# Two stages per layer, run one after the other, become one software pipeline over both layers (32 iterations)

## The chip, the cores and the metric

One program on one core of a Trainium2 chip. The core has five engines that run their own instruction streams in order and meet at semaphores: TensorE (PE, with its weight loads shown as PEld), VectorE (DVE), ScalarE (ACT), GpSimd (POOL) and SyncE (SP, which here only issues DMAs). The metric is the device time of one execution in microseconds (us), as a median of the runs.

## The reference, cut to what matters

The model runs eight sublayers over x of 128 sequences x 64 tokens x 128 channels. The change touches the last one, two layers of local attention with a gated feed-forward:

```
for l in range(2):
    h = shift_token(x)                 # right half of the channels comes from the token before
    q, k, v = split(h @ wqkv[l])       # 8 heads of 64
    q = l2norm(q) * q_scale; k = l2norm(k) * k_scale
    q, k = rotary_xpos(q, k)           # q*cos*scale + rotate_half(q)*sin*scale, k with 1/scale
    x = x + (softmax(causal(8 q k^T)) @ v) @ wo[l]
    h = layernorm(shift_token(x)) * lg + lb
    a, g = split(h @ w1[l] + b1[l])    # 341 columns each
    x = x + (a * gelu(g)) @ w2[l] + b2[l]
```

The window of 64 is the length of a sequence, so attention is within a sequence, and two sequences fill a tile of 128 rows. All matmuls are float32. The rest of the kernel (the first six sublayers and the decoder layer) is the same before and after.

## The kernel before

The 8192 rows are 64 tiles of 128 rows, in 16 groups of T = 4 tiles; the residual Y (and the entry X) stay in SBUF. `run_stage` runs one stage after the other, each with its own buffers, semaphores and weight loads, and clears the semaphores at its end. Behind `small_attentions` and `decoder_layer` come four stages: `window_attention(0)`, `gated_ffn(0, False)`, `window_attention(1)`, `gated_ffn(1, True)`.

`window_attention` is a pipeline over tiles. In step n, PE does queries and keys of tile n+7 (L2005, `queries_and_keys`), scores of tile n+1 (a bf16 matmul that writes the causal mask, L1964, and 16 products on 64x64 quarters of the array, L1972), values of tile n+5 (L1993), transposed probabilities of n-2 (L2014), the output projection of n-3 (L2046), probabilities times values of n-2 (L2033) and the transposed heads of n+2 (L2022). Once per group it transposes the shifted rows (L218) and does a matmul with a shift matrix (L2079). Each role owns its PSUM bank for the whole stage: QK has banks 0 and 1, QKT 2 and 3, V, SC, PTP and AV one each, and the projection, the shifted rows and the transposed rows reuse V's bank. DVE multiplies queries and keys by two tables (L1897, L1902), sums the squares (L1878) and does the softmax around ScalarE's Exp. The root of l2norm is eleven small DVE instructions per group (`inverse_root_step`, L1845 to L1854): a floor, a seed by integer arithmetic on the float's bits and three Newton steps. POOL adds the two products (L1831), multiplies by the root (L1826) and divides by the softmax sum (L1815).

`gated_ffn` is a pipeline over groups. SP shifts Y into `hs` by three DMAs per group, two groups ahead (L2139, L2142); DVE takes the statistics (L194, L198); POOL the rstd (L203, L205); ACT the normalised rows (L2229); PE transposes them (L218), multiplies by w1 (L2242), DVE gates with ACT's Gelu (L2211, L2175), PE multiplies by w2 (L2262), and DVE adds (L2194). The last stage adds the entry X on POOL (L2165) and stores.

The order of work on every engine is the order written in the `step` functions; nothing schedules it. The loops are partly hardware loops (`Fori`).

Of the kernel before, what the change touches and what calls it, by code (L numbers as in the profile page):

```python
# [81 lines left out]
def transformer_program(nc, x, ctxT, mask1T, mask2T, weights, out):  # L82
    ctx = ExitStack()
    with ctx:
# [1636 lines left out]
        NEWTON = 11  # L1721

        def window_attention(lyr):

            wa = {n: sem("wa_" + n) for n in (
                "tab", "sh", "shr", "shl", "hTp", "hT", "qk", "pv", "sq", "va", "n2", "rot", "sum", "nw", "qkn", "qkTp", "qkT",
                "sc", "mx", "sub", "exp", "den", "rden", "pn", "pTp", "pT", "av", "o", "y", "Y")}
            lanes = range(LANES)
            pre = f"F3_{lyr}_"
            with ExitStack() as c:  # L1730
                def sb(n, shape, dt=F32):
                    return c.enter_context(nc.sbuf_tensor(f"wa{lyr}_{n}", shape, dt))
                wqkv = sb("wqkv", [P, 3 * INNER])
                wo = sb("wo", [P, 4, D])
                shift = sb("shift", [P, P])
                rope = sb("rope", [P, 4 * HEAD_DIM])
                tab = sb("tab", [P, 4, HEAD_DIM])
                own_tab = sb("own_tab", [P, 2, HEADS, HEAD_DIM])
                other_tab = sb("other_tab", [P, 2, HEADS, HEAD_DIM])
                hs = sb("hs", [P, T, D])  # L1740
                sq = [sb(f"sq{l}", [P, 2 * INNER]) for l in lanes]
                qk = [sb(f"qk{l}", [P, T, 2 * INNER]) for l in lanes]
                tb = [sb(f"tb{l}", [P, 2 * INNER]) for l in lanes]
                va = [sb(f"va{l}", [P, T, INNER]) for l in lanes]
                ss = [sb(f"ss{l}", [P, T, 2 * HEADS]) for l in lanes]
                y_ = [sb(f"y{l}", [P, T * 2 * HEADS]) for l in lanes]
                t_ = [sb(f"t{l}", [P, T * 2 * HEADS]) for l in lanes]
                qkT = [sb(f"qkT{l}", [P, 8, P]) for l in lanes]
                pr = [t[:, :, :].rearrange("p t c -> p (t c)").rearrange("p (n k) -> p n k", k=SEQ) for t in h]
                pT = sb("pT", [P, 4, P])  # L1750
                mx, den = sb("mx", [P, 8]), sb("den", [P, 8])
                rden = [sb(f"rden{l}", [P, 8]) for l in lanes]
                oT = [sb(f"oT{l}", [P, 4, P]) for l in lanes]
                with nc.Block() as block:
                    @block.sync
                    def _(sp):
                        load(sp, wqkv[:, :], pre + "wqkv")
                        load(sp, wo[:, :, :].rearrange("p a b -> p (a b)"), pre + "wo")
                        load(sp, shift[:, :], "shift")
                        load(sp, rope[:, :], "rope")  # L1760
                        load(sp, tab[:, :, :].rearrange("p a b -> p (a b)"), pre + "scales")
                        sp.wait_ge(loaded, loads[0])
                with nc.Block() as block:
                    @block.vector
                    def _(dve):
                        flat = tab[:, :, :].rearrange("p a b -> p (a b)")
                        nc.vector.tensor_tensor(flat, flat, rope[:, :], ALU.mult).then_inc(wa["tab"], 1)
                        dve.wait_ge(wa["tab"], 1)
                        for a, wide in ((0, own_tab), (2, other_tab)):
                            op = nc.vector.tensor_copy(wide[:, :, :, :], tab[:, a:a + 2, :].unsqueeze(2).to_broadcast(  # L1770
                                [P, 2, HEADS, HEAD_DIM]))
                        op.then_inc(wa["tab"], 1)
                        dve.wait_ge(wa["tab"], 2)

                UNITS = 2 * T
                AHEAD = 7
                VALUES_AHEAD = 5  # L1780
# [4 lines left out]
                def uv(i, k):  # L1785

                    return UNITS * i + (k + 1)

                def halves(bank0, bank1):
                    return [bank[:, 0:4 * SEQ].rearrange("p (c q) -> p c q", c=4) for bank in (bank0, bank1)]  # L1790

                outputs = halves(AV, PTP)

                def tile_row(t, i, k):
                    return t[:, bass.ds(UNITS * i + k, 1), :].rearrange("p a c -> p (a c)")

                with nc.Block() as block:
                    @block.gpsimd
                    def _(pool):
                        def step(i, n):
                            g = n // T
                            if n % T == T - 1 and group_exists(i, g + 3):
                                if group_exists(i, g + 2):
                                    hold(pool, "pool", wa["hTp"], gv(i, g + 2))
                                nc.gpsimd.tensor_copy(hs[:, :, 0:D // 2], group_rows(Y, i, g + 3)[:, :, 0:D // 2]
                                                      ).then_inc(wa["shl"], 1)  # L1810
                            k = n - 1
                            if tile_exists(i, k):
                                hold(pool, "pool", wa["rden"], uv(i, k))
                                p = pr[k % 4]
                                nc.gpsimd.tensor_tensor(p, p, rden[k % 2][:, :].unsqueeze(2).to_broadcast([P, 8, SEQ]),  # L1815
                                                        ALU.mult).then_inc(wa["pn"], 1)
                            k = n + 2
                            if tile_exists(i, k):
                                m = k // T

                                hold(pool, "pool", wa["nw"], 2 * NEWTON * i + NEWTON * (m + 1))
                                hold(pool, "pool", wa["sum"], uv(i, k))
                                q = qk[m % 2][:, k % T, :].rearrange("p (n d) -> p n d", d=HEAD_DIM)
                                r = y_[m % 2][:, 2 * HEADS * (k % T):2 * HEADS * (k % T + 1)].unsqueeze(2).to_broadcast(
                                    [P, 2 * HEADS, HEAD_DIM])
                                nc.gpsimd.tensor_tensor(q, q, r, ALU.mult).then_inc(wa["qkn"], 1)  # L1826
                            k = n + AHEAD - 1
                            if tile_exists(i, k):
                                hold(pool, "pool", wa["rot"], uv(i, k))
                                q = qk[k // T % 2][:, k % T, :]  # L1830
# [127 lines left out]
                    def _(pe):  # L1958
# [37 lines left out]
                        def queries_and_keys(i, n):  # L1996
                            k = n + AHEAD
                            t = k % T
                            if t == 0:
                                pe.wait_ge(wa["hT"], gv(i, k // T))  # L2000
# [381 lines left out]
```

## Time and profile before

| | |
|---|---|
| median of 3 runs | 2659.22 us (2658.6 to 2660.7) |
| profiled execution | 2658.96 us, span 2657.2 us |
| PE busy | 87% of the span |
| DVE, ACT, POOL busy | 74%, 61%, 50% |
| mean granted TensorE clock | 0.97 |
| share of the four last stages | from 1192 us to the end of the span |

The span runs from the first to the last instruction of the profiled execution; the execution is 1.8 us longer than its span. Busy shares are averages over stages with different limits, so each stage is read by itself.

### The profile page before, as it was taken

What the parts mean: (1) busy time and instruction counts of PE and PEld (TensorE: products, weight loads), DVE (VectorE), ACT (ScalarE), POOL (GpSimd) and SP (SyncE); (2) the same over time, 40 slices, a digit from 0 to 9 for tenths busy, and PEclk for the clock granted to TensorE, in tenths of its full rate; (3) what the DMA queues carried; (4) which work ended last, traced back from release to release, by engine and by line L of the source; (5) the groups of instructions that cost most, each with busy time, mean ns of one, the idle gap of its engine ahead of it and who ended that gap; (6) DMA issues with size and microseconds to landing.
All of it is one profiled execution on the core that took longest, in us unless ns stands there. A gap on an engine that the chain in (4) does not pass through costs nothing. (4 is left out here: it accounts for less than half of the span.)

```text
span 2657.2 us, 77152 instructions
## 1 busy us (share of the span) xinstructions
PE 2316.4 (87%) x29773; PEld 1628.9 (61%) x29773; DVE 1963.7 (74%) x4950; ACT 1627.9 (61%) x3044; POOL 1339.2 (50%) x1338
## 2 busy tenths in 40 slices
PE   3888899999999699966899999969868999999699
PEld 2666677777777477742566666646525666666465
DVE  4899988889888557765888888734458888887344
ACT  2888888888888467742555555544335555555443
POOL 4677643333433157764666666621046666666321
PEclk9999999999999899987999999989989999999899
DMA  3000110100000000000000000011100000000121
GB/s 118 18 19 18 34 34 27 34 18 19 18 15 14 9 22 18 22 12 10 2 1 0 0 0 0 2 26 31 28 9 1 1 0 0 0 1 2 25 63 48
DMA packets 58932, 47.91 MB, mean 18 GB/s; under 512 B 36000, under 2 KB 45344, under 8 KB 58400
## 3 DMA queue, kind: packets, MB, share of 16 engines
q1 hardware_dynamic: 58656, 44.10, 6.0%
q8 instruction: 189, 3.10, 0.5%
q14 instruction: 87, 0.71, 0.1%
HBM read 31.57 MB, written 4.19 MB: 13 GB/s over the span
## 5 line engine op out<-in xcount | busy, mean ns | idle before, releaser
L1831 POOL TENSOR_TENSOR wa_qk<-wa_qk,wa_tb 128x1024 f32<-128x1024 f32 x128 | 302.2, 2361 | 50.1 <-DVE wa_tb L1902 49.7
L2005 PE MATMUL PS<-wa_wqkv,hT 128*128 128x512 f32 x512 | 263.9, 641 | 70.4 <-ACT hT L1949 35.6
L1826 POOL TENSOR_TENSOR wa_qk<-wa_qk,wa_y 128x1024 f32<-128x1024 f32 x128 | 243.6, 1903 | 158.9 <-DVE wa_y L1854 158.9
L683 DVE TENSOR_REDUCE sa_nmx<-PS 128x16 f32<-128x1024 f32 x192 | 228.4, 1217 | 31.1 <-PE PS L1026 30.5
L1815 POOL TENSOR_TENSOR h<-h,wa_rden 128x512 f32<-128x512 f32 x128 | 133.6, 1044 | 223.9 <-DVE wa_rden L1888 223.9
L1897 DVE TENSOR_TENSOR wa_qk<-PS,wa_own_tab 128x1024 f32<-128x1024 f32 x128 | 156.7, 1224 | 83.4 <-ACT wa_sq L1927 80.0
L1927 ACT ACTIVATE wa_sq<-PS 128x1024 f32<-128x1024 f32 x128 | 131.0, 1023 | 126.4 <-PE PS L2005 126.4
L1063 PE MATMUL PS<-ident,Y 128*128 128x128 f32 x1536 | 200.0, 279 | 3.2 <-ACT Y L896 2.6
L854 ACT ACTIVATE Y<-PS 128x1024 f32<-128x1024 f32 x192 | 187.3, 1019 | 14.2 <-PE PS L1063 13.7
L1941 ACT ACTIVATE wa_oT<-PS 128x256 f32<-128x256 f32 x256 | 84.4, 381 | 173.5 <-PE PS L2033 173.5
L2005 PEld LDWEIGHTS PS<-wa_wqkv,hT 128*128 128x128 f32 x512 | 94.2, 200 | 156.8 <-issue 125.1
L1063 PEld LDWEIGHTS PS<-ident,Y 128*128 128x128 f32 x1536 | 171.1, 143 | 25.5 <-issue 19.0
L2242 PE MATMUL PS<-hT,gf_w 128*128 128x512 f32 (+1 forms) x384 | 180.8, 611 | 2.7 <-ACT hT L2220 1.9
L1972 PEld LDWEIGHTS PS<-wa_qkT 64*64 64x64 f32 x4096 | 130.9, 136 | 75.1 <-issue 75.1
L1931 ACT ACTIVATE wa_va<-PS 128x512 f32<-128x512 f32 x128 | 76.4, 597 | 162.3 <-PE PS L1993 162.3
L2046 PE MATMUL PS<-wa_wo,wa_oT 128*128 128x128 f32 x1024 | 146.8, 286 | 29.8 <-ACT wa_va L1931 28.0
L552 POOL TENSOR_SCALAR ve<-mv 128x4 f32<-128x4 f32 x96 | 18.5, 193 | 290.9 <-DVE mv L640 286.8
L2046 PEld LDWEIGHTS PS<-wa_wo,wa_oT 128*128 128x128 f32 x1024 | 123.9, 191 | 56.6 <-ACT wa_va L1931 54.7
L1945 ACT ACTIVATE wa_qkT<-PS 128x1024 f32<-128x1024 f32 x128 | 131.0, 1023 | 43.2 <-PE PS L2022 43.2
L1902 DVE TENSOR_TENSOR wa_tb<-PS,wa_other_tab 128x1024 f32<-128x1024 f32 x128 | 155.5, 1215 | 0.0
L1878 DVE TENSOR_REDUCE wa_ss<-wa_sq 128x16 f32<-128x1024 f32 x128 | 154.7, 1209 | 0.0
L698 DVE TENSOR_TENSOR Y<-PS,sa_nmx 128x1024 f32<-128x1024 f32 x128 | 151.9, 1207 | 0.6
(306 smaller groups left out, 5959.4 us busy)
## 6 DMA issues: line engine op xcount, KB each, us to landing
sa_cg<-ctx_t SPq DMA_DIRECT2D x48, 256.0 KB, 3.0
sa_mraw<-mask_batch_t SPq DMA_DIRECT2D x32, 128.0 KB, 2.8
dl_cg<-ctx_t SPq DMA_DIRECT2D x16, 256.0 KB, 2.7
gf_hs<-Y SPq DMA_DIRECT2D x32, 128.0 KB
y_rows<-gf_xo SPq DMA_DIRECT2D x16, 256.0 KB, 2.3
gf_hs<-Y SPq DMA_DIRECT2D x64, 63.0 KB
wa_wqkv<-weights SPq DMA_DIRECT2D x2, 768.0 KB, 4.2
early<-weights SPq DMA_DIRECT2D x1, 1365.0 KB, 5.9
```

The source lines that it names most:

```text
L683: nc.vector.tensor_reduce(nmx[u][:, :, :].rearrange("p r n -> p (r n)"), SC[u].rearrange("p (n k) -> p n k", k=SEQ), op=ALU.max, axis=AX, ...
L698: nc.vector.tensor_tensor(pr[u].rearrange("p (n k) -> p n k", k=SEQ), SC[u].rearrange("p (n k) -> p n k", k=SEQ), nmx[u][:, :, :].rearrang ...
L854: nc.scalar.activation(dst, src, ACT.Copy).then_inc(at[done], 1)
L1063: op = nc.tensor.transpose(PTP[u][:, k * P:(k + 1) * P], pr[u][:, k * P:(k + 1) * P], ident[:, :])
L1826: nc.gpsimd.tensor_tensor(q, q, r, ALU.mult).then_inc(wa["qkn"], 1)
L1831: nc.gpsimd.tensor_tensor(q, q, tb[k % 2][:, :], ALU.add).then_inc(wa["sum"], 1)
L1878: nc.vector.tensor_reduce(ss[k // T % 2][:, k % T, :], sq[k % 2][:, :].rearrange("p (n d) -> p n d", d=HEAD_DIM), op=ALU.add, axis=AX).the ...
L1897: nc.vector.tensor_tensor(qk[k // T % 2][:, k % T, :].rearrange("p (n d) -> p n d", d=HEAD_DIM), src, heads(own_tab[:, :, :, :]), ALU.mult)
L1902: nc.vector.tensor_tensor(tb[k % 2][:, :].rearrange("p (n s d) -> p n s d", s=2, d=hd), swapped, heads(other_tab[:, :, :, :]).rearrange("p ...
L2005: op = nc.tensor.matmul(QK[:, j * INNER:(j + 1) * INNER], hT[k // T % 2][:, t * P:(t + 1) * P], wqkv[:, j * INNER:(j + 1) * INNER], start= ...
L2046: op = nc.tensor.matmul(V[:, 0:D], oT[k % 2][:, c_, :], wo[:, c_, :], start=(c_ == 0), stop=(c_ == 3))
L2242: op = nc.tensor.matmul(PS[0:n, pair(m, k) + j, :], w1[:, j * HID + at:j * HID + at + n], hT[m % 2][:, :], start=True, stop=True)
```

## The change

`window_attention` and `gated_ffn` go, and one stage `local_layers` takes their place. It counts 32 groups (TOTAL, 16 per layer), and step n works on five groups at once: the shift and transposed rows of group n, the rotations of n-1, the attention of n-2, the first part of the feed-forward of n-3, and its end with the sum into Y of n-4 (stored in step n-5). Layer 1 follows layer 0 without a break, since group 16 needs only group 0's result. All steps are written out (no hardware loops).

- PSUM banks belong to no role any more: each product names the bank that is free at its place in the step, and `after_last` waits for the last reader of what was there.
- The token shift of the attention goes from PE, POOL and ACT to three DMAs by SP (`shift`), as it was in the feed-forward (`shift_ffn`).
- The root: POOL takes the floor (`floor`), ACT takes Ln and Exp with scale -0.5 (`logarithms`, `seeds`), DVE does one Newton step (`refine_root`) in place of three.
- The feed-forward's normalised rows go from four ACT instructions to four on POOL (`normalise_rows`), and DVE's small product for their bias (L2199) goes.
- The weights of both layers are loaded at the start of the stage.

```diff
-                QK = PS[:, 0:2, :].rearrange("p b c -> p (b c)")
-                QKT = PS[:, 2:4, :].rearrange("p b c -> p (b c)")
-                V, SC, PTP, AV = (PS[:, b, :] for b in range(4, 8))
+                QK = [PS[:, b:b + 2, :].rearrange("p b c -> p (b c)") for b in (2, 0, 4, 0)]
+                QKT = [PS[:, b:b + 2, :].rearrange("p b c -> p (b c)") for b in (6, 4, 6, 0)]
+                SC = [PS[:, b, :].rearrange("p (n k) -> p n k", k=SEQ) for b in (3, 5, 4, 6)]
+                PTP = [PS[:, b, :] for b in (6, 3, 6, 7)]
+                V = [PS[:, b, :] for b in (6, 4, 2, 3)]
...
+                        def shifted(dst, m, done):
+                            y, right = rows(Y, m), slice(D // 2, D)
+                            sp.dma_start(dst[:, :, 0:D // 2], y[:, :, 0:D // 2]).then_inc(done, 16)
+                            for b in range(2):
+                                first, last = SEQ * b, SEQ * (b + 1) - 1
+                                sp.dma_start(dst[first + 1:last + 1, :, right], y[first:last, :, right]).then_inc(done, 16)
...
+                        def shift_ffn(m):
+                            after(sp, "Y", m, T - 1)
+                            after(sp, "nm", m - 1)
+                            after(sp, "bn", m - 1)
+                            shifted(fs, m, lo_fs)
...
+                        def normalise_rows(m):
+                            after(pool, "rs", m)
+                            after(pool, "hT2", m - 1)
...
+                                op = nc.gpsimd.tensor_scalar(nh[:, t, :], fs[:, t, :], mv[l][:, t, 0:1], rstd[l][:, t:t + 1],
+                                                             ALU.subtract, ALU.mult)
+                            op.then_inc(at["nm"], 1)
...
+                        def refine_root(m):
+                            s, y = ss[m % 2][:, :, :].rearrange("p t n -> p (t n)"), root[m % 2][:, :]
+                            after(dve, "seed", m)
+                            nc.vector.scalar_tensor_tensor(tmp[:, :], y, -0.5, y, ALU.mult, ALU.mult).then_inc(at["rt1"], 1)
...
+                        def statistics(m):
+                            dve.wait_ge(lo_fs, 48 * (m + 1))
+                            for t in range(T):
+                                op = nc.vector.bn_stats(st[m % 2][:, t, :], fs[:, t, :])
...
+                        def logarithms(m):
+                            after(act, "fl", m)
+                            after(act, "kn", m - 2, T - 1)
+                            nc.scalar.activation(root[m % 2][:, :], ss[m % 2][:, :, :].rearrange("p t n -> p (t n)"), ACT.Ln
+                                                 ).then_inc(at["ln"], 1)
+
+                        def seeds(m):
+                            after(act, "ln", m)
+                            nc.scalar.activation(root[m % 2][:, :], root[m % 2][:, :], ACT.Exp, scale=-0.5).then_inc(at["seed"], 1)
...
+                        def transpose_ffn(m):
+                            after(pe, "nm", m)
+                            after_last(pe, m, (("sb", 0, -1), ("Y", 0, 0)))
+                            transposes(HT2, nh).then_inc(at["hT2"], 1)
...
-        for lyr in range(DEPTH):
-            run_stage(lambda: window_attention(lyr))
-            run_stage(lambda: gated_ffn(lyr, lyr == DEPTH - 1))
+        run_stage(local_layers)
```

How PE's instructions stood in the middle of an attention stage, for one tile: queries and keys, mask and scores, values, transposed probabilities, output projection, probabilities times values, transposed heads.

```order
L2005 MATMUL PS<-wa_wqkv,hT 128x512 x2
L1964 MATMUL PS<-causal_bf,ident_bf 128x512
L1972 MATMUL PS<-wa_qkT 64x64 x16
L1993 MATMUL PS<-wa_wqkv,hT 128x512
L2014 MATMUL PS<-ident,h 128x128 x4
L2046 MATMUL PS<-wa_wo,wa_oT 128x128 x4
L2033 MATMUL PS<-wa_pT,wa_va 64x64 x16
L2022 MATMUL PS<-ident,wa_qk 128x128 x8
```

PE in the middle of a step of the change, from the scores of the third tile (L2318, L2324) over the feed-forward's transposed rows (L218 from `hT`), its w1 products (L2386, L2398) and w2 products (L2407) to the first transposed probabilities (L2336) and the next group's rows (L218 from `lo_hs`).

```order
L2324 MATMUL PS<-lo_qkT 64x64 x16
L218 MATMUL PS<-ident,hT 128x128 x4
L2318 MATMUL PS<-causal_bf,ident_bf 128x512
L2324 MATMUL PS<-lo_qkT 64x64 x16
L2386 MATMUL PS<-hT,lo_w 128x512 x2
L2386 MATMUL PS<-hT,lo_w 85x512
L2277 MATMUL PS<-lo_wqkv,hT 128x512 x2
L2407 MATMUL PS<-lo_w,lo_uT 128x128 x12
L2398 MATMUL PS<-hT,lo_w 128x512
L2336 MATMUL PS<-ident,h 128x128 x4
L218 MATMUL PS<-ident,lo_hs 128x128 x4
```

The same kinds of products stand there, and those of the feed-forward, which had a stage of their own, now lie between the attention's.

ACT at the end of an attention group before: the shift's copy, Exp, squares, values, probabilities.

```order
L1945 ACTIVATE wa_qkT<-PS 128x1024
L1949 ACTIVATE hT<-PS 128x512
L1921 ACTIVATE h<-h 128x512
L1927 ACTIVATE wa_sq<-PS 128x1024
L1931 ACTIVATE wa_va<-PS 128x512
```

ACT at the end of a step of the change (L2136 transposed rows, L2170 probabilities, L2149 Ln, L2154 Exp, L2183 the attended values, L2144 the squares of the next group's first tile).

```order
L2136 ACTIVATE hT1<-PS 128x512
L2170 ACTIVATE lo_pT1<-PS 128x512
L2149 ACT_TABLE_LOAD
L2149 ACTIVATE lo_root0<-lo_ss0 128x64
L2154 ACT_TABLE_LOAD
L2154 ACTIVATE lo_root0<-lo_root0 128x64
L2183 ACTIVATE lo_oT0<-PS 128x4x64 x2
L2183 ACTIVATE lo_oT1<-PS 128x4x64 x2
L2144 ACTIVATE lo_sq0<-PS 128x1024
```

Two table loads stand around Ln, and a third stands in each step ahead of the three Gelus (L2198); before, a stage had one at most.

DVE at the start of a step of the change: the last sum of the attention of n-3 (L2029), rotation and squares of n-1 (L1978, L1996, L1987), statistics of the shifted rows of n-3 (L2034, L2041), then the softmax of n-2 (L2010, L2015).

```order
L2029 TENSOR_TENSOR Y<-PS,Y 128x128
L1978 TENSOR_TENSOR lo_qk<-PS,lo_own_tab 128x1024
L1996 TENSOR_REDUCE lo_ss<-lo_sq 128x16
L2034 BN_STATS st<-lo_fs 128x6 x4
L2041 BN_AGGR mv<-st 128x2 x4
L1987 TENSOR_TENSOR lo_tb<-PS,lo_other_tab 128x1024
L2010 TENSOR_REDUCE lo_mx<-PS 128x8
L2015 TENSOR_TENSOR h<-PS,lo_mx 128x512
```

The statistics wait for DMAs that start only after the first row, and the softmax stands behind them; in the stage before, the shifted rows were issued two groups ahead.

## Rows read from the trace of the kernel before

**Rows 1.** The page, busy time of each engine

```profile
PE 2316.4 (87%) x29773; PEld 1628.9 (61%) x29773; DVE 1963.7 (74%) x4950; ACT 1627.9 (61%) x3044; POOL 1339.2 (50%) x1338
```

**Rows 2.** Busy time by stretch, one per stage: span, then busy us (instructions)

```profile
core 0: us, PE busy (x) PEld busy (x) DVE busy (x) ACT busy (x) POOL busy (x), PEclk, DMA share, GB/s
1195.00:1770.00 575.00, 500.24 (x5920) 333.81 (x5920) 425.26 (x691) 290.29 (x480) 342.83 (x214) 0.97 0.01 3
1770.00:1935.00 165.00, 141.28 (x647) 85.06 (x647) 68.23 (x211) 69.14 (x131) 19.60 (x33) 0.92 0.14 34
1935.00:2500.00 565.00, 497.35 (x5914) 332.44 (x5914) 423.91 (x688) 290.56 (x479) 342.36 (x213) 0.98 0.01 2
2500.00:2657.00 157.00, 138.33 (x640) 83.47 (x640) 69.23 (x208) 68.31 (x129) 39.21 (x48) 0.95 0.21 54
```

**Rows 3.** Timeline of ACT, the transposed rows of the first and seventh group

```profile
1422.83 0.59 ACT L1949 ACTIVATE hT<-PS 128x512 f32<-128x512 f32 x1
...
1618.59 0.59 ACT L1949 ACTIVATE hT<-PS 128x512 f32<-128x512 f32 x1
```

**Rows 4.** Timeline of PE, one tile of attention (start, us, idle before)

```profile
1565.72 0.60 PE L2014 MATMUL PS<-ident,h 128*128 128x128 f32 x4
1566.57 1.16 PE L2046 MATMUL PS<-wa_wo,wa_oT 128*128 128x128 f32 x8 [0.25 <-ACT wa_va L1931]
1567.65 0.69 PE L2033 MATMUL PS<-wa_pT,wa_va 64*64 64x64 f32 x32
1568.28 1.09 PE L2022 MATMUL PS<-ident,wa_qk 128*128 128x128 f32 x8
...
1572.32 1.12 PE L1993 MATMUL PS<-wa_wqkv,hT 128*128 128x512 f32 x2
1573.28 0.60 PE L2014 MATMUL PS<-ident,h 128*128 128x128 f32 x4
```

**Rows 5.** Timeline of PE, the change of group

```profile
1584.76 0.60 PE L218 MATMUL PS<-ident,wa_hs 128*128 128x128 f32 x4
1586.71 1.96 PE L2005 MATMUL PS<-wa_wqkv,hT 128*128 128x512 f32 x4 [1.35 <-ACT hT L1949]
```

**Rows 6.** The chain that ended last, one group of feed-forward

```profile
2575.97 0.44 PE PS L218 x4
2576.41 2.68 PE PS L2262 x24
2579.09 5.37 PE PS L2242 x12
```

**Rows 7.** Busy time by stretch: steady attention, steady feed-forward (columns of rows 2)

```profile
1600.00:1665.00 65.00, 60.67 (x741) 41.08 (x741) 52.77 (x87) 36.18 (x60) 42.67 (x27) 1.00 0.00 0
...
2530.00:2615.00 85.00, 85.00 (x401) 51.56 (x400) 40.88 (x130) 41.55 (x81) 24.53 (x30) 1.00 0.24 62
```

**Rows 8.** Groups by line, of the whole span: one DVE and one POOL instruction

```profile
L1897 DVE TENSOR_TENSOR wa_qk<-PS,wa_own_tab 128x1024 f32<-128x1024 f32 x128 | 156.7, 1224 | 83.4 <-ACT wa_sq L1927 80.0
L601 POOL TENSOR_SCALAR h<-X,mv,rstd 128x128 f32<-128x128 f32 x64 | 50.2, 795 | 1.8
```

**Rows 9.** Timeline, from the shift's first DMA issue to the rstd

```profile
2501.18 0.68 SPq L2139 DMA_DIRECT2D gf_hs<-Y  x1
...
2505.25 0.87 DVE L194 BATCH_NORM_STATS2 st<-gf_hs 128x6 f32<-128x128 f32 x4 [9.14 <-DMA gf_hs<-Y]
...
2507.12 1.02 POOL L205 TENSOR_TENSOR rstd<-ve,mhalf 128x4 f32<-128x4 f32 x1
```

**Rows 10.** Timeline of ACT around a table load

```profile
2513.48 1.65 ACT L2229 ACTIVATE h<-gf_hs,gf_nb,rstd 128x128 f32<-128x128 f32 x4 [0.42 <-DVE gf_nb L2199]
...
2515.14 1.28 ACT L2211 ACT_TABLE_LOAD   x1
...
2516.68 0.69 ACT L2211 ACTIVATE gf_gl<-PS,columns 128x512 f32<-128x512 f32 x1 [0.25 <-PE PS L2242]
```

**Rows 11.** Timeline, start of the first attention stage: weights, first squares

```profile
1192.46 0.33 SPq L128 DMA_DIRECT2D wa_wqkv<-weights  x1
...
1208.18 1.02 ACT L1927 ACTIVATE wa_sq<-PS 128x1024 f32<-128x1024 f32 x1 [3.87 <-PE PS L2005]
```

**Rows 12.** The chain that ended last, its last piece

```profile
2653.11 0.69 DVE gf_xo L2194
```

More of the change, by code:

```diff
@@ L1756, in _, with weights_of @@
                     def _(sp):
[L1757 to L1763, printed above, removed]
+                        def weights_of(dst, name, event, l):
+                            a, cols = OFFSET[name]
+                            sp.dma_start(dst, weights[:, a:a + cols]).then_inc(fetched[l][event], 16)
@@ L1955, in _, with copy_hT, squares @@
-                        run_steps(act, UNITS, step)
+                        def copy_hT(m):
+                            after(act, "hT", m)
+                            for event in ("QK", "V"):
+                                after(act, event, m - 2, T - 1)
+                            nc.scalar.activation(hT1[m % 2][:, :], HT, ACT.Copy).then_inc(at["hTc"], 1)
+                        def squares(t, m):
+                            k = T * m + t
+                            after(act, "QK", m, t)
+                            after_tile(act, "n2", k - SQ_RING)
+                            if k < SQ_RING:
+                                act.wait_ge(ready["tab"], 2)
+                            nc.scalar.activation(sq[k % SQ_RING][:, :], QK[t], ACT.Square).then_inc(at["sq"], 1)
@@ new lines, in values @@
+                        def values(t, m):
+                            after(pe, "hTc", m)
+                            weights_here(m, "wqkv", 16)
+                            after_last(pe, m, (
+                                (("Y", 1, 1),),
+                                (("Y", 2, 1), ("ot", 2, 0)),
+                                (("ot", 0, -1), ("FX", 0, 3)),
+                                (("PTc", 1, 0),),)[t])
+                            nc.tensor.matmul(V[t], hT1[m % 2][:, t * P:(t + 1) * P], wqkv[layer(m)][:, 2 * INNER:3 * INNER],
+                                             start=True, stop=True).then_inc(at["V"], 1)
@@ new lines, in scores @@
+                        def scores(t, m):
+                            after(pe, "Tc", m, t)
+                            after_last(pe, m, (
+                                (("ot", 0, -1), ("Y", 0, 1)),
+                                (("Tc", 1, 0),),
+                                (("Tc", 1, 0),),
+                                (("Tc", 2, 0),),)[t])
+                            q = qkT[t % 2]
+                            nc.tensor.matmul(SC[t], ident_bf[:, :], causal_bf[:, :].unsqueeze(1).to_broadcast([P, 8, SEQ]),
@@ new lines, in project_ffn @@
+                        def project_ffn(m):
+                            after(pe, "u", m, NHC - 1)
+                            after_last(pe, m, (("u", 2, 0),))
+                            for t in range(T):
+                                for k, (_, n) in enumerate(HID_CHUNKS):
+                                    n += k == NHC - 1
+                                    op = nc.tensor.matmul(OP[:, t * P:(t + 1) * P], uT[k][0:n, t * P:(t + 1) * P],
+                                                          w2[layer(m)][0:n, k, :], start=(k == 0), stop=(k == NHC - 1))
+                            op.then_inc(at["O"], 1)
@@ L2271, in transformer_program @@
+                        for n in range(TOTAL + 6):
+                            step(n)
         stages = [
```

1020 lines of the change are left out of this document (564 added, 456 removed).

## The prediction

> **What bounds the kernel now.** I read the page's busy shares first: PE is the busiest engine of the span [rows 1], but a share over the span mixes stages. So I cut the span into stages [rows 2]. The four stages that the change replaces begin with the first weight load at 1192.46 [rows 11] and end with the span at 2657.2: 1464.7 us. In each, PE is the busiest, by 138 of 157 us up to 500 of 575.
>
> Then one period of each kind of stage. Attention: seven copies of transposed rows, six groups apart, stand 195.76 us apart [rows 3], so 32.63 us a group. Feed-forward: 0.44 + 2.68 + 5.37 = 8.49 us a group [rows 6], and PE is busy in all 85 of 85 us [rows 7]: it is bound by PE, nothing else.
>
> Attention is almost bound by PE. A tile takes 1573.28 - 1565.72 = 7.56 us [rows 4]. Four transposes occupy PE for 0.44 [rows 6], so the projection could start at 1566.16; it starts at 1566.57, since V's bank is still to be read by ACT. That wait of 0.41 comes each tile, and 7.15 us are PE's own work. (The view itself counts only 0.25 as idle, as it models a matmul's end; this would make 7.31.) At the change of group PE has a second wait, of 1.35 us in the view, for ACT's copy through the same bank [rows 5]. Both are waits on V's bank, not on an engine that is short of time.
>
> So the steady parts are 32 x (32.63 + 8.49) = 1315.8 us, and the other 149 us are four times filling and emptying a pipeline, with weight loads between.
>
> **The change, part by part.**
>
> *PE's work per iteration.* Four tiles at 7.15, the transposed rows 0.44 (say 0.45), the feed-forward 8.49: 37.5 us. The shift matmul goes, and it is in none of these terms. With 7.31 a tile it would be 38.2.
>
> *The other engines.* A window of 65 us is 1.99 groups, one of 85 is 10.0 feed-forward groups [rows 7]. DVE: 52.77/1.99 + 40.88/10.0 = 30.6 us, less eight of the eleven root instructions. ACT: 36.18/1.99 + 41.55/10.0 = 22.3, plus three table loads of 1.28 [rows 10], less the four normalising instructions (1.65, rows 10): 24.5, plus two small ones. POOL: 42.67/1.99 + 24.53/10.0 = 23.9, plus four normalising instructions of 0.795 [rows 8]: 27.1. None comes near 37.5. PE stays the bound, and what ACT and POOL gain in work costs nothing by itself; it costs only where a product waits behind it.
>
> *The waits for V's bank* (0.41 a tile, 1.35 a group) go, as no bank is bound to a role; they are not in the 37.5.
>
> *The moved step with the longest way* is the feed-forward's shift. Before it was issued two groups ahead; now it starts when DVE has added the last tile's attention, in the same step that needs it. From first issue to landed and read is 2505.25 - 2501.18 = 4.07 us, and to the end of the rstd 2507.12 + 1.02 - 2501.18 = 6.96 [rows 9]. With about 0.6 ahead (PE's last projection to the sum in Y, my estimate) and four POOL instructions of 0.795, `nm` comes 10.7 us after the step's start. PE has by then in front of `transpose_ffn`: four transposed heads (1569.21 - 1568.28 = 0.93 each), two values (0.96 each, both rows 4), three scores and one w1 product. Queries, keys and scores are 1572.32 - 1569.21 = 3.11 [rows 4]; a w1 product of one chunk is 5.37/6 = 0.9 [rows 6], so two of them for queries and keys are 1.8, and scores are 1.3. Sum 3.7 + 1.9 + 3.9 + 0.9 = 10.4. The two are even, to 0.3 us. DVE stands still at `statistics` until the landing, with the softmax of the current group queued behind it, but the score of the fourth tile and the queries of n-1 that wait for that softmax come after 10.4 too. If the landing is later by some time, PE waits that time in each iteration; if sooner, nothing.
>
> *Root by Ln and Exp.* Floor, two loads (2.56), two small activations and three DVE instructions, some 5 us, begin once the squares of the fourth tile are summed. In a step PE then still has three projections, six products of queries and keys, and values, over 10 us, and POOL's first multiplication is needed only in the next step. I price it at nothing. What stands behind the loads on ACT is the copy of the last two attended values, which the last two projections need; they have about 1 us to spare. Uncovered it would cost up to 2.56 us per iteration.
>
> I take 0.5 us per iteration of waits for all this (lower bound nothing, upper about 2.5): 30 full steps, 15 us.
>
> *Filling.* Before, it took 15.7 us from the first weight load to the first squares [rows 11]; now a shift by DMA (4.07, rows 9) stands there as well, but the same weights are fetched beside it. Then DVE works off three instructions of 1.22 [rows 8] for each of four tiles, 14.7, as there is no other work, and then the root, 5. Less what overlaps: 33 us to the first transposed heads. PE does 12 us of its work in it (six queries and keys, one value, two transposed rows). Once, not four times.
>
> *Uneven steps* (the second to fourth and the last ones lack PE work that covers the handovers): 8 us, my estimate, between 0 and 20.
>
> *Emptying.* After the last projection: shift, statistics, rstd and normalisation 10.7, then transposes, ACT's copy, w1, three Gelus, gating, w2: about 24 us, in which PE does the 8.5 us that are in its sum: 16 us idle. Then the sum into the output begins at 2653.11 in the kernel before, and the span ends 4.1 later [rows 12]; I put 3.4 behind that sum.
>
> *The sum.* 1192.5 + 33 + (32 x 37.5 - 12 = 1188) + 15 + 8 + 16 + 3.4 = 2456. The profiled execution of before took 1.8 us more than its span and stands 0.3 us below the median of the runs, so the forecast is 2458. The new stage is then 1263 us in place of 1465. Half of the 201 us is the four fillings that become one, half the period (41.1 to 38.0).
>
> **The rivals.**
>
> *Handovers set the period.* The row that counts is the landing of the shift. Nothing else is on the queue, which speaks against; 4.07 us was seen with two groups' issues in a row [rows 9], and the exact way through 35 products in a step is long. With 2 us of waits per iteration and 7.31 a tile: 15 us become 60, 20 more for PE's own work: 2523; with one of the two around 2500.
>
> *A table load costs more than its row.* In the trace the load begins at 2515.14, right as the instruction before it ends (2515.13), and takes 1.28; the Gelu starts 0.26 after it, released by PE [rows 10]. So there is at most 0.26 of anything else around it. Were each of the three followed by as much again, the attended values would be late by 2.6 less the 1 us of slack: 1.6 x 31 = 50, 2508. The Trainium skill (Scalar Engine: Activation LUTs, "What ACT_TABLE_LOAD costs") states this: a drain of 1.38 us with each load, 2.66 in all. The row contradicts it here. The same page says that one set holds exp and ln, so that Ln then Exp would need one load; the program has two.
>
> *The other side: slower than before.* DVE waits at `statistics` for the landing, and PE cannot go past `transpose_ffn`, so a late landing is a toll on every iteration. It decides from (2659 - 2458)/30 = 6.7 us more per iteration, a landing 10.8 us after the first issue in place of 4.07. Only a queue that delays the small packets would do that. The one row for it [rows 9] is against it.
>
> *Less than forecast.* No waits at all and even steps: 2458 - 15 - 8 = 2435; a few us less if filling is shorter.
>
> **How the numbers follow.** The forecast (PE bound, 2430 to 2490) 0.62; handovers, 2490 to 2530, 0.22; table loads, 2508, 0.05; below 2430 0.05; slower than before 0.05; no change 0.01. The predicted time is 2458. The range of 8 in 10 is 2428 to 2520. A change within 0.2% (5.3 us) is about what a measurement of this kernel cannot tell from none: faster 0.94, same 0.01, slower 0.05.
>
> **What would show it.** In the windows of the new stage: PE busy over 95%, at a granted clock of 1.00. From one group's transposed rows to the next: 37.5 to 38.5 us. In the groups by line: PE idle ahead of `transpose_ffn` under 0.5 us a time, and a DVE idle of about 2 us ahead of the statistics, released by a DMA. ACT: 96 table loads in all, 1.28 us each, nothing behind them. First transposed heads some 33 us after the stage's start. I am wrong if PE's idle time is over 2 us per iteration, or if PE's own work takes more than 38 us because the mixed order drains the array more often than the ordered one.

## The result, and the profile after

The change takes 2423.89 us in the median (2420.17 to 2425.19, 4 runs) against 2659.18: ratio 0.911, 95% interval 0.910 to 0.913. The forecast was 2458 with a range of 2428 to 2520. The direction and the mechanism (PE stays the bound, its waits go) held, but the time lies 4 us below the range and 34 us below the forecast.

The page of the kernel after: span, busy time of each engine, and two of its 40-slice lines.

```profile
span 2421.3 us, 75303 instructions
...
PE 2230.8 (92%) x29709; PEld 1601.8 (66%) x29709; DVE 1867.7 (77%) x4662; ACT 1696.3 (70%) x3040; POOL 1440.2 (59%) x1459
...
PE   3888899999999977999489999999999999999997
...
PEclk7999999999999998999799999999999999999998
```

A slice is 60.5 us. From slice 21 on there is one stage, where [rows 2] showed four: slice 21 (the end of its filling) has an 8, slices 22 to 39 have nines, and the last one (its emptying) a 7.

Busy time by stretch after (columns as in rows 2): 500 us in the middle of the new stage.

```profile
1300.00:1800.00 500.00, 498.41 (x5516) 340.17 (x5515) 373.83 (x632) 333.31 (x516) 346.27 (x256) 1.00 0.07 15
```

PE is busy 99.7% of the time, where steady attention had 60.67 of 65 us [rows 7]. The other engines are at 67 to 75%: in these 500 us PE's work sets the pace.

The timeline of ACT after, transposed rows of four groups in a row, and the last:

```profile
1502.08 0.59 ACT L2136 ACTIVATE hT<-PS 128x512 f32<-128x512 f32 x1
1538.96 0.59 ACT L2136 ACTIVATE hT<-PS 128x512 f32<-128x512 f32 x1
1575.86 0.59 ACT L2136 ACTIVATE hT<-PS 128x512 f32<-128x512 f32 x1
1612.75 0.59 ACT L2136 ACTIVATE hT<-PS 128x512 f32<-128x512 f32 x1
...
2315.10 0.59 ACT L2136 ACTIVATE hT<-PS 128x512 f32<-128x512 f32 x1
```

The period is 36.89 us, for attention and feed-forward of one group; [rows 3] and [rows 6] gave 32.63 + 8.49 = 41.12. Nineteen groups from 1612.75 to 2315.10 take 36.97 each: nearly all take 36.88 to 36.92, and a few hold a wait (37.24 and 37.90 are the longest of these nineteen).

What PE waited for between the first transposed heads and the end of the last attention (the chain of waits: total, times, longest):

```profile
PE PS L218 <- POOL hT L1918: 4.1, 6, 1.1
PE PS L2306 <- POOL lo_qk L1897: 1.1, 1, 1.1
PE PS L2277 <- issue: 0.6, 1, 0.6
PE PS L2358 <- ACT lo_pT L2170: 0.5, 1, 0.5
PE PS L2306 <- DVE lo_tb L1987: 0.2, 1, 0.2
```

6.5 us in 1162. Both waits on V's bank [rows 4, 5] are gone, and the longest way of the forecast, `nm`, is the only one that comes up more than once.

The 4.2 us per group can be read off the rows. The waits that went are 4 x 0.41 [rows 4] and, at the change of group, 1586.71 - 1584.76 - 0.44 = 1.51 [rows 5]: 3.15 in all. The matmul with the shift matrix went as well, 0.43 from start to start in the kernel before:

```profile
1576.77 0.60 PE L2079 MATMUL PS<-Y,wa_shift 128*128 x2
1577.20 1.88 PE L2005 MATMUL PS<-wa_wqkv,hT 128*128 128x512 f32 x4
```

What is left, 0.66, is PE's own remaining work, which became shorter; the part on the prediction comes back to it. No run takes apart how much of the rest each piece of the change brought (banks, order, the shift by DMA, the steps written out without hardware loops).

### The profile page after: what moved, and what is told of

Its sections match the earlier page's. It is cut to its first block and busy times, and to the rows that moved or that the text cites. A ratio compares the mean times of both kernels' runs of the same rounds, so it can differ in the third digit from the quotient of the medians.

```text
span 2421.3 us, 75303 instructions
## 1 busy us (share of the span) xinstructions
PE 2230.8 (92%) x29709; PEld 1601.8 (66%) x29709; DVE 1867.7 (77%) x4662; ACT 1696.3 (70%) x3040; POOL 1440.2 (59%) x1459
## 5 line engine op out<-in xcount | busy, mean ns | idle before, releaser
L1883 POOL TENSOR_TENSOR lo_qk<-lo_qk,lo_tb 128x1024 f32<-128x1024 f32 x128 | 301.7, 2358 | 30.4 <-DVE lo_tb L1987 27.8
L2277 PE MATMUL PS<-lo_wqkv,hT 128*128 128x512 f32 x512 | 246.4, 605 | 7.1 <-DVE lo_tb L1987 2.9
L683 DVE TENSOR_REDUCE sa_nmx<-PS 128x16 f32<-128x1024 f32 x192 | 228.4, 1217 | 31.3 <-PE PS L1026 30.9
L1897 POOL TENSOR_TENSOR lo_qk<-lo_qk,lo_root 128x1024 f32<-128x1024 f32 x128 | 239.5, 1903 | 21.5 <-DVE lo_root L2006 21.5
L1901 POOL TENSOR_TENSOR h<-h,lo_rden 128x512 f32<-128x512 f32 x128 | 133.5, 1043 | 159.2 <-DVE lo_rden L2025 159.1
L2144 ACT ACTIVATE lo_sq<-PS 128x1024 f32<-128x1024 f32 x128 | 131.0, 1024 | 122.8 <-PE PS L2277 112.5
L854 ACT ACTIVATE Y<-PS 128x1024 f32<-128x1024 f32 x192 | 187.3, 1019 | 12.6 <-PE PS L1063 12.2
L2324 PEld LDWEIGHTS PS<-lo_qkT 64*64 64x64 f32 x4096 | 129.4, 134 | 50.1 <-issue 50.1
L1978 DVE TENSOR_TENSOR lo_qk<-PS,lo_own_tab 128x1024 f32<-128x1024 f32 x128 | 155.4, 1214 | 1.2 <-ACT lo_sq L2144 1.2
L1987 DVE TENSOR_TENSOR lo_tb<-PS,lo_other_tab 128x1024 f32<-128x1024 f32 x128 | 154.8, 1209 | 0.0
L1996 DVE TENSOR_REDUCE lo_ss<-lo_sq 128x16 f32<-128x1024 f32 x128 | 150.9, 1199 | 0.6 <-ACT lo_sq L2144 0.6
L2324 PE MATMUL PS<-lo_qkT 64*64 64x64 f32 x4096 | 146.9, 221 | 0.0
L2372 PE MATMUL PS<-lo_wo,lo_oT 128*128 128x128 f32 x1024 | 138.0, 278 | 0.0
```

What stands on the lines that cost most here:

```text
L683: nc.vector.tensor_reduce(nmx[u][:, :, :].rearrange("p r n -> p (r n)"), SC[u].rearrange("p (n k) -> p n k", k=SEQ), op=ALU.max, axis=AX, ...
L854: nc.scalar.activation(dst, src, ACT.Copy).then_inc(at[done], 1)
L1883: nc.gpsimd.tensor_tensor(q, q, tb[k % TB_RING][:, :], ALU.add).then_inc(at["sm"], 1)
L1897: nc.gpsimd.tensor_tensor(q, q, r, ALU.mult).then_inc(at["kn"], 1)
L1978: nc.vector.tensor_tensor(qk[k % QK_RING][:, :].rearrange("p (n d) -> p n d", d=HEAD_DIM), QK[t].rearrange("p (n d) -> p n d", d=HEAD_DIM) ...
L1987: nc.vector.tensor_tensor(tb[k % TB_RING][:, :].rearrange("p (n s d) -> p n s d", s=2, d=hd), swapped, heads(other_tab[layer(m)]).rearrang ...
```

## The experiments

Executions differ by some us in the part ahead of the new stage, which no experiment touches. So beside the medians I give the stage's own length in the profile, from the last rows that the decoder layer writes (L1480) to the end of the span: 1466.3 us before, 1231.0 after.

**How much slack does the way to `nm` have?** The changed kernel with four more normalisations ahead of the four that count:

```diff
                             for t in range(T):
+                                nc.gpsimd.tensor_scalar(spare[:, t, :], fs[:, t, :], mv[l][:, t, 0:1], rstd[l][:, t:t + 1],
+                                                        ALU.subtract, ALU.mult)
+                            for t in range(T):
```

> The changed kernel, with four more row normalisations on GpSimd (into a buffer that nobody reads) ahead of the four that the feed-forward's transposes wait for: nm comes 3.1 us later in each step. Theory A (the way sum in Y, shift by DMA, statistics, rstd, normalise is covered by TensorE's work to about 0.1 us): TensorE waits 2.9 to 3.1 us in each of 32 steps, 92 to 100 us more than the changed kernel's 2424, so 2516 to 2524. Theory B (the way has slack, and the period is TensorE's work with room to spare): under 1 us per step, 2424 to 2456.

Measured: 2579.61 us (2578.19 to 2582.52), 156 more than the change, ratio to before 0.971 [0.969, 0.972]. There is no slack, but both theories had the price too low. The timeline of PE and a stretch of the same run show why (idle time before an instruction in brackets; the second to last figures of the stretch are granted clock, DMA share and GB/s):

```profile
1474.23 1.11 PE L218 MATMUL PS<-ident,hT 128*128 128x128 f32 x4 [4.05 <-POOL hT L1922]
1475.14 0.63 PE L2322 MATMUL PS<-causal_bf,ident_bf 128*128 128x512 bf16 x1
1475.70 1.97 PE L2328 MATMUL PS<-lo_qkT 64*64 64x64 f32 x32
...
1474.20:1484.00 9.80, 9.77 (x58) 6.08 (x59) 3.73 (x6) 5.89 (x8) 6.65 (x4) 0.74 0.01 2
```

PE waits 3.0 to 4.1 us, in place of nothing, and then the four transposes take 1.11 us and 32 score instructions 1.97, which took 0.66 and 1.15 in the kernel without the delay: the granted clock is 0.74 in this stretch, so for half of it PE ran at 1.2 GHz. The period is 42.0 us in the mean of 28 (41.4 to 44.0), 5.0 more than the change's 36.99: 3.2 of waiting and some 1.9 of slower work behind it.

**Is PE the bound in every step?**

```diff
+                            transposes(HT, hs)
                             transposes(HT, hs).then_inc(at["hT"], 1)
```

> The changed kernel, with the four transposes of the next group's rows done twice: 0.44 us more work for TensorE per step, nothing else changed. Theory A (TensorE is the bound in every step): the whole 0.44 x 32 = 14 us comes on top, 2438, period 37.33 in place of 36.89. Theory B (a loop over several engines sets the period and TensorE has gaps to spare): under 4 us, 2424 to 2428.

Measured: 2434.56 us (2432.09 to 2437.09), 10.7 more; the period is 37.34, which is 0.45 more, and the stage is 1243.2 us long, 12.2 more. Theory A: what PE is given, it needs in full in each step. The total is 2 to 3 us short of the 14 forecast; in the profiles the filling to the first transposed heads is 1.7 us shorter (34.7 against 36.4 behind the decoder's last rows).

**Does the root's new form matter?** Integer seed and three Newton steps on VectorE, at the place of `refine_root`; Ln and Exp and their loads gone:

```diff
+                            nc.vector.tensor_scalar(y.bitcast(I32), s.bitcast(I32), -0.5, RSQRT_SEED, ALU.mult, ALU.add
+                                                    ).then_inc(nw, 1)
+                            for k in range(3):
...
-                                logarithms(n - 1)
-                                seeds(n - 1)
```

> The changed kernel, with the root as before the change: seed by integer arithmetic and three Newton steps on VectorE, in the place of the one step; ScalarE's Ln and Exp and their two table loads are gone, one Exp load per step stays. Theory A (the root lies in TensorE's shade in either form): period 36.9 as before, filling shorter or longer by under 2 us, 2422 to 2428. Theory B (the seeds on ScalarE were worth something in the pipeline): seven more small VectorE instructions with their waits, some 2.5 us, show in the period: up to 2424 + 75 = 2499.

Measured: 2426.38 us (2423.15 to 2429.02), 2.5 more, with ranges that overlap; period 36.89 as in the change. The stage is 4.3 us longer, of which one wait for the first multiplied heads (2.8) and one for a sum in Y (1.2) are visible. The two forms of the root give the same period, with the two loads around Ln or without them: Theory A, within its 2422 to 2428.

**What is a seam between stages worth?** The new stage once per layer (TOTAL = GROUPS, layer given by the caller):

```diff
-        run_stage(local_layers)
+        for lyr in range(DEPTH):
+            run_stage(lambda: local_layers(lyr))
```

> The changed kernel as two stages of 16 steps' groups, one for each layer: the pipeline is emptied and filled once more. In the changed kernel the filling has 22 us in which TensorE does none of its share (34 less 12), the emptying 24 (32.5 less 8.5), and a stage's end and the loads about 2. Theory A (this is what a seam costs): 44 to 50 us more than 2424, 2468 to 2474. Theory B (a seam is cheaper, as the weights and the shift run beside the emptying): under 30, below 2454.

Measured: 2463.18 us (2459.92 to 2467.95), 39 more than the change, ratio 0.926 [0.924, 0.927]; the stages are 41.4 us longer together. It is between the theories, nearer to A: emptying and filling cost about 40 us, somewhat less than my sum of 44 to 50. This is a seam of the new stage with itself; a seam between two of the old stages was not taken out by itself.

**Would attention alone be bound by PE too?** The changed kernel without the feed-forward: its shift, statistics, products and gates are left out, and the sum that ended it adds X to Y in both layers. It computes something else and serves only to time the attention.

```diff
-                                gate_inputs(n - 3)
-                                project_ffn(n - 4)
...
+                            nc.vector.tensor_tensor(dst, rows(X, m), rows(Y, m), ALU.add).then_inc(at["FX"], 1)
```

> The changed kernel without the feed-forward (its shift, statistics, products, gates and sum are left out, the second layer's output is the attention's sum plus X). Theory A (attention alone in the new order is bound by TensorE too: 36.89 less the feed-forward's products, 0.49 + 2.68 + 2.68 + 2.6 = 8.4): a period of 28.4 to 28.7. Then laying the feed-forward beside it gave nothing to the period, and the whole gain there is the waits that went. Theory B (attention alone is bound by a way over several engines, and the feed-forward's products fill its gaps): a period of 30 or more.

Measured: 2192.56 us (2191.99 to 2193.13, 2 runs). The timeline of ACT in this run, and PE's waits from 1400 to 1660, 8.6 groups:

```profile
1547.35 0.59 ACT L2135 ACTIVATE hT<-PS 128x512 f32<-128x512 f32 x1
1577.59 0.59 ACT L2135 ACTIVATE hT<-PS 128x512 f32<-128x512 f32 x1
1607.84 0.59 ACT L2135 ACTIVATE hT<-PS 128x512 f32<-128x512 f32 x1
...
PE PS L2357 <- DVE lo_tb L1988: 7.4, 8, 0.9
PE PS L2276 <- issue: 5.7, 9, 0.6
```

The period is 30.24, Theory B. By itself the attention's new order waits 1.5 us a group (13.1 / 8.6): 0.9 for DVE's rotation, and 0.6 for which the view names no releaser ("issue"). With the feed-forward beside it the period is 36.89, though the feed-forward alone took 8.49: 30.24 + 8.49 = 38.73. So 2.4 us of the 4.2 us per group come from the attention's new form (banks, order, and 0.43 for the shift matmul that is gone), and 1.8 us from laying the feed-forward beside it: 1.5 for the waits that it fills, and the rest for shorter intervals of PE's work.

**Can the old structure lose its wait by order alone?** The kernel before, with the heads' transposes ahead of the probabilities and the projection, so that V's copy has time:

```diff
+                            if tile_exists(i, n + 2):
+                                transpose_heads(i, n + 2)
                             if tile_exists(i, n - 2):
                                 transpose_probabilities(i, n - 2)
```

> The kernel before, with one line moved: in each tile step TensorE transposes the heads ahead of the probabilities and the projection, so that 0.93 us of work lies between the values and the projection, which wait for each other on one bank. Theory A (the wait on V's bank and the restart behind it are 0.41 + 0.14 a tile, and nothing else stands behind it): 0.4 to 0.55 us a tile, 51 to 70 us over 128 tiles, 2589 to 2608. Theory B (another wait takes its place, since the heads' transposes now wait for GpSimd): under 20 us, or slower.

Measured: 2656.3 us (2652.81 to 2662.02), ratio 1.000 [0.999, 1.001]: Theory B. The timeline of PE in this run:

```profile
1563.33 0.60 PE L2014 MATMUL PS<-ident,h 128*128 128x128 f32 x4
1563.77 1.06 PE L2046 MATMUL PS<-wa_wo,wa_oT 128*128 128x128 f32 x8
1564.75 0.69 PE L2033 MATMUL PS<-wa_pT,wa_va 64*64 64x64 f32 x32
...
1582.88 1.96 PE L2005 MATMUL PS<-wa_wqkv,hT 128*128 128x512 f32 x4 [1.74 <-ACT hT L1949]
...
1589.95 1.98 PE L2005 MATMUL PS<-wa_wqkv,hT 128*128 128x512 f32 x4
1592.21 0.39 PE L1964 MATMUL PS<-causal_bf,ident_bf 128*128 128x512 bf16 x1 [0.28 <-DVE h L1873]
```

The projection starts right behind the probabilities, as intended (1563.77 - 1563.33 = 0.44), and most tiles take 7.1 us. Then PE waits longer at the change of group (1.74 against 1.35 in [rows 5]), and the mask behind the queries and keys waits for DVE. Most groups take 31.4 to 32.0 us, at least 0.6 less than before, but six of 29 take 33.6. In those the clock fell behind a wait of 1.7 us. The queries and keys at the change of such a group, and a stretch of 2 us in them (the third to last figure is the granted clock):

```profile
1517.28 3.46 PE L2005 MATMUL PS<-wa_wqkv,hT 128*128 128x512 f32 x4 [1.71 <-ACT hT L1949]
...
1518.00:1520.00 2.00, 2.00 (x4) 0.80 (x3) 1.68 (x6) 0.00 (x0) 0.95 (x1) 0.50 0.00 0
```

They take 3.46 us where they took 1.96 in [rows 5]. The mean over twelve groups is 32.3 us against 32.6, and nothing of it shows in the total. A single wait moved is not a wait removed: of 1.64 us a group, longer waits, new ones and the slower clock took back all but 0.3.

This run also sizes a term. The projection takes 0.98 us with no wait ahead; in [rows 4], behind the wait, it took 1.08. A tenth of a microsecond of what I had booked as PE's own work belonged to the wait.

**Filling and emptying.** Tables and first weights ahead of the first shift; then also ten products without a reader in PE's idle time before the last group's feed-forward; then eleven more in the filling; and the change itself, on the same chip as the last two:

```diff
+                            if l == 0:
+                                weights_of(rope, "rope", "tab", l)
...
+                        def keep_busy(bank, count):
+                            for _ in range(count):
+                                nc.tensor.matmul(PS[:, bank, :].rearrange("p (t c) -> p t c", t=T), ident[:, :], X[:, 0:T, :],
+                                                 start=True, stop=True)
...
+                            if m == TOTAL - 1:
+                                keep_busy(0, 10)
```

> The changed kernel, with the tables' three loads and the first weights issued ahead of the first shift and of the wait for the memsets. Theory A (the first squares at 13.4 us after the first issue wait for the tables alone): tables ready some 4 us sooner, and as much off the whole: 2420. Theory B (the first rows or weights take the place of the tables): under 1.5 us, 2423 to 2424.

> The changed kernel, tables loaded first, and ten products of 128x512 without a reader (8.6 us) in the 9.4 us in which TensorE stands idle before the last group's feed-forward. Theory A (in the changed kernel the last w1 products take 5.40 us in place of 2.68 and the transposes 1.11 in place of 0.66, since the idle time lets the granted clock fall to 1.2 GHz): 3 us less than the changed kernel with tables first. Theory B (the transposes then come later, as the extra products run over): as much or more.

> As the run with a busy TensorE at the end, and eleven more products without a reader in the first two steps, ahead of the first rows and in the two gaps behind them, so that the clock is at 2.4 GHz when the first queries and keys come. Theory A (the first products at 1.2 GHz stand on the way of the filling): first transposed heads 2 to 4 us sooner, and as much off the whole. Theory B (VectorE sets the filling, 16 instructions of 1.2 us in a row): under 1 us.

> The changed kernel itself, timed on the same chip as the two runs beside it, so that differences of a few us can be read: 2424, ratio 0.911.

| kernel | median us | lowest to highest | stage's length in the profile |
|---|---|---|---|
| the change again | 2423.69 | 2421.52 to 2425.24 | 1231.6 |
| tables first | 2422.80 | 2419.10 to 2424.88 | 1228.7 |
| and busy at the end | 2423.30 | 2420.61 to 2428.29 | 1231.7 |
| busy at both ends | 2417.26 | 2416.10 to 2422.85 | 1224.4 |

The first row's ratio to before is 0.911 [0.910, 0.912], the last one's 0.910 [0.908, 0.911]. Tables first (measured on another chip) is a miss: the stage is 2 to 3 us shorter, nearer to A's 4 than to B, but the median moves by 1, within the spread. Busy at the end was forecast 3 us below tables first and cannot be told from it or from the change: a miss. Busy at both ends is 6 us lower in the median and 7 in the stage's length; but the intervals of the ratios overlap and two of five runs lie at 2422.8, so it is probably faster than the change and than tables first, not surely. Its profile, one of the three faster runs, agrees with Theory A: the first transposed heads come 32.5 us behind the decoder's last rows, against 36.0 in the change again and 35.9 with tables first. The rest of its gain lies at the end: from PE's last product ahead of the idle time (it starts at 2385.91) to the end of the span it takes 29.6 us, the change again 33.1, tables first 31.6, busy at the end 31.3. The end of the kernel after, and under it the same place in the run that was busy at both ends:

```profile
2399.14 1.11 PE L218 MATMUL PS<-ident,hT 128*128 128x128 f32 x4 [9.39 <-POOL hT L1918]
2401.17 5.40 PE L2386 MATMUL PS<-hT,lo_w 128*128 128x512 f32 x6 [0.92 <-ACT hT L2191]
2406.41 2.84 PE L2407 MATMUL PS<-lo_w,lo_uT 128*128 128x128 f32 x24
```

```profile
2386.76 8.75 PE L2260 MATMUL PS<-X,ident 128*128 128x512 f32 x20
2396.33 0.66 PE L218 MATMUL PS<-ident,hT 128*128 128x128 f32 x4 [0.82 <-POOL hT L1918]
2397.91 2.81 PE L2395 MATMUL PS<-hT,lo_w 128*128 128x512 f32 x6 [0.92 <-ACT hT L2191]
```

The six instructions of the w1 gates take 5.40 us after 9.39 us of idleness, and 2.81 after products without a reader. But what the ten products at the end are worth stays open. In the run that was busy at the end only, the same ten stood before them and the six took 4.51 us, at a granted clock of 0.73 from 2404.0 to 2410.4; with tables first and nothing in the idle time they took 4.42, and in the change again 5.46. These differences between runs are as large as the effect that was looked for.

## Why the prediction was wrong: its own steps

The bound was right (PE, at a granted clock of 1.00), and so was the mechanism: waits on V's bank and three seams go, nothing takes their place. What failed is sizes, and the largest is **PE's work per iteration**: forecast 37.5 us, measured 36.89, 19.5 of the 34 us. The next is the allowance of 0.5 us of waits per iteration, of which 0.1 came (12 us), and with it the 8 us for uneven steps. The sum's terms, from 1192.46 (the first DMA issue before, taken as the start of the new stage too) to the end of the span after:

| term | forecast | measured | difference |
|---|---|---|---|
| filling to the first transposed heads | 33 | 34.2 | +1.2 |
| PE's work, 32 periods less 12 | 1188 | 1168.5 | -19.5 |
| waits in full steps | 15 | 2.9 | -12 |
| uneven steps (what is left over) | 8 | -1 | -9 |
| emptying, idle part | 16 | 20.5 | +4.5 |
| behind the last sum | 3.4 | 3.6 | 0 |
| total | 1263 | 1229 | -34 |

Measured terms: first heads at 1226.67; the work is 32 x 36.89 - 12; the waits are 28 periods from 1279.34 to 2315.10, 1035.8 less 28 x 36.89; the last attention ends at 2388.73, the last sum at 2417.69, with 8.5 us of PE's share between them. The 28 periods have their 2.9 us of waits in a few steps (the longest periods are 38.31, 37.90 and 37.24).

**PE's work per iteration.** I had taken the 7.15 us of one tile from [rows 4] as fixed and let only a higher value (7.31) into the range. The timeline of PE after shows products of the same kind with other neighbours:

```profile
1464.93 1.06 PE L2372 MATMUL PS<-lo_wo,lo_oT 128*128 128x128 f32 x8
1465.92 0.69 PE L2358 MATMUL PS<-lo_pT,lo_va 64*64 64x64 f32 x32
1466.55 1.16 PE L2372 MATMUL PS<-lo_wo,lo_oT 128*128 128x128 f32 x8
1467.54 1.88 PE L2277 MATMUL PS<-lo_wqkv,hT 128*128 128x512 f32 x4
1469.35 0.69 PE L2358 MATMUL PS<-lo_pT,lo_va 64*64 64x64 f32 x32
...
1471.80 1.05 PE L2372 MATMUL PS<-lo_wo,lo_oT 128*128 128x128 f32 x8
1472.69 1.88 PE L2277 MATMUL PS<-lo_wqkv,hT 128*128 128x512 f32 x4
1474.41 1.05 PE L2372 MATMUL PS<-lo_wo,lo_oT 128*128 128x128 f32 x8
1475.30 1.02 PE L2289 MATMUL PS<-lo_wqkv,hT 128*128 128x512 f32 x2
1476.16 1.04 PE L2306 MATMUL PS<-ident,lo_qk 128*128 128x128 f32 x8
```

Read from start to start, the projection takes 0.99 after 64x64 work or after transposes (those ahead of the first row), and 0.89 after a product of 512 columns; it was 1.08 after a wait. Heads transposed after values take 0.87, in [rows 4] 0.93. Queries and keys take 1.81 when 64x64 work follows and 1.72 when the projection follows. Over a whole step PE's own work is 0.66 us less than the rows of before gave: the four projections 0.59 less (4.35 to 3.76), values 0.12, heads 0.10 and the feed-forward 0.07 less, queries and keys 0.18 more, transposed probabilities 0.04 more. Of the projections' 0.59, four times 0.10 is what the run with the heads first measured: it belonged to the wait on V's bank, not to the product. The rest, some 0.2 to 0.3 us, goes with other neighbours; that is argued from these rows, and no run isolates it.

**The waits.** I wrote that `nm` and PE's arrival at `transpose_ffn` are even to 0.3 us. The timeline of one step after:

```profile
1475.50 0.29 DVE L2029 TENSOR_TENSOR Y<-PS,Y 128x128 f32<-128x128 f32 x1
1475.82 0.65 SPq L1821 DMA_DIRECT2D lo_fs<-Y  x1
...
1479.66 0.87 DVE L2034 BATCH_NORM_STATS2 st<-lo_fs 128x6 f32<-128x128 f32 x4 [1.61 <-DMA lo_fs<-Y]
...
1482.46 3.13 POOL L1918 TENSOR_SCALAR hT<-lo_fs,mv,rstd 128x128 f32<-128x128 f32 x4
...
1485.65 0.66 PE L218 MATMUL PS<-ident,hT 128*128 128x128 f32 x4
```

POOL ends at 1485.59, PE starts at 1485.65, with no idle time before it: 10.3 us from the step's start at 1475.30, where I had 10.7 and 10.4. First issue to landed is 3.84 us, before 4.07 [rows 9]. That step was right. But then I added 0.5 us per iteration "for all this", and uneven steps of 8 us, which came out of no row: what came was 0.1 us per iteration, and nothing for uneven steps. The experiment with a later `nm` says what stands behind that edge: no slack, and each microsecond there costs more than itself.

**Root and tables.** Right: nothing per step. The loads take 1.28 us and nothing follows, as in [rows 10]; the stage has 95 of them. ACT at the end of a step after:

```profile
1466.29 1.28 ACT L2149 ACT_TABLE_LOAD   x1
1467.59 0.26 ACT L2149 ACTIVATE lo_root<-lo_ss 128x64 f32<-128x64 f32 x1
1467.86 1.28 ACT L2154 ACT_TABLE_LOAD   x1
1469.16 0.26 ACT L2154 ACTIVATE lo_root<-lo_root 128x64 f32<-128x64 f32 x1
```

The gap behind a load is 0.02 us, in all of these rows. The page of the Trainium skill weighed in the prediction (ScalarE: Activation LUTs, "What ACT_TABLE_LOAD costs") puts a drain of 1.38 us with each load; this trace does not show one.

**Filling** came out right in part by luck. After, the first DMA issue stands at 1193.58, so the filling itself took 33.1 us. But the 33 had an overlap in it that no row gave, and it priced PE at full clock. The trace has a granted clock of 0.69 from 1190 to 1230, and twelve instructions of the first queries and keys take 7.43 us, where four take 1.88 in the steady part:

```profile
1200.77 7.43 PE L2277 MATMUL PS<-lo_wqkv,hT 128*128 128x512 f32 x12 [1.92 <-DMA lo_wqkv<-weights]
```

In the profile that was busy at both ends, with products without a reader ahead of them and between, the filling is 3.5 us shorter.

**Emptying** was mis-sized the other way, by 4.5 us: the transposes and the w1 products ran at a granted clock of 0.60 (2400 to 2408) behind PE's idle time, 1.11 and 5.40 us in place of 0.66 and 2.68, where I had priced them at full clock. That is 3.2 of the 4.5; the rest I cannot assign.

**Half and half.** Of the 235 us, 32 x (41.12 - 36.99) = 132 are the period and 104 the seams. I had about 100 and 101. The range failed because its lower end took away waits but assumed that PE's work could only be more than read.

## What to carry to other kernels

When waits are to go, PE's remaining work can be less than the rows around the waits suggest: here a product after a wait took 0.10 us more, and its neighbours moved it by as much again, so take the shortest interval of its kind for the lower end of the range. Where the sum by rows says that two ways are even, leave the allowance out of the forecast and put it into the range. And before giving one wait a price, look what stands next behind it: moving one line in the old kernel removed 1.64 us of waits a group and gained 0.3, too little to show in the total, while the whole change (banks, order, the shift by DMA, and another stage's work in the gaps) gained 4.2 us of 41.

## What the runs showed of the hardware

An idle time of TensorE of 4.1 us was followed by a stretch of 9.8 us at a granted clock of 0.74, in which instructions took up to 1.7 times as long (1.97 against 1.15 us), and such waits of 3 to 4 us made a delay of 3.1 us cost 5.0 per step. Waits of 1.35 us in the kernel before [rows 5] left the clock at 1.00 [rows 7]. In the run with the heads first a wait of 1.71 us was followed by 2 us at 0.50, and one of 1.74 in another group was not (the queries and keys behind it took 1.96 us, as in [rows 5]): waits of the same length had either outcome. PE could be busy 99.7% of 500 us at a granted clock of 1.00. A product's interval from start to start depended on its neighbours: 0.89, 0.99 or 1.08 us for the same eight instructions of the output projection.
